# A pipelined convolution and attention kernel: a new order of calls on four engines, with a new plan of the PSUM work banks

## The edit

The lists of calls of TensorE, ScalarE, VectorE and GpSimd are put in another order in the fill, the turn and the drain. The DMA queue's list, the functions that are called and their operands stay as they are, and each engine does the same instructions as before. The plans of the four work banks follow the new order of TensorE's calls and give out other banks, so that a call may wait for another earlier user.

```diff
@@ -45,41 +45,42 @@
 
 
 BANK_PLAN = [
-    ("as", 0, 2), ("as", 1, 0), ("conv", 0, 1), ("as", 2, 0), ("conv", 1, 1), ("at", 0, 3), ("conv", 2, 0),
-    ("as", 3, 1), ("conv", 3, 2), ("at", 1, 3), ("at", 2, 1), ("conv", 4, 0), ("conv", 5, 3), ("at", 3, 2),
-    ("av", 0, 1), ("av", 1, 3), ("pv", 0, 0), ("up2", 0, 2), ("gn", 0, 0), ("pv", 1, 3), ("k", 0, 1), ("v", 0, 0),
-    ("qq", 0, 3), ("pj", 0, 1), ("kk", 0, 2), ("pv", 2, 0), ("up2", 1, 1), ("kk", 1, 0), ("q", 0, 2), ("qq", 1, 3),
-    ("v", 1, 1), ("vv", 0, 1), ("k", 1, 0), ("pv", 3, 2), ("q", 1, 0), ("vv", 1, 3), ("pj", 1, 2),
+    ("as", 0, 1), ("conv", 0, 0), ("as", 1, 1), ("as", 2, 0), ("conv", 1, 3), ("at", 0, 1), ("as", 3, 0),
+    ("conv", 2, 2), ("at", 1, 3), ("conv", 3, 0), ("at", 2, 2), ("conv", 4, 1), ("conv", 5, 2), ("at", 3, 0),
+    ("av", 0, 3), ("av", 1, 1), ("pv", 0, 0), ("gn", 0, 2), ("up2", 0, 3), ("pv", 1, 1), ("k", 0, 3), ("v", 0, 0),
+    ("pj", 0, 2), ("qq", 0, 1), ("kk", 0, 3), ("pv", 2, 0), ("up2", 1, 3), ("kk", 1, 1), ("q", 0, 2), ("v", 1, 3),
+    ("qq", 1, 0), ("k", 1, 2), ("pv", 3, 3), ("vv", 0, 0), ("q", 1, 1), ("pj", 1, 3), ("vv", 1, 0),
 ]
...
@@ -716,11 +717,11 @@
             def fill_program():
                 fold(0)
                 fold(1)
+                make_weights()
                 conv(0, 0)
                 conv(0, 1)
                 conv(0, 2)
                 conv(0, 3)
-                make_weights()
                 conv(0, 4)
...
             def turn_program(it):
@@ -814,137 +815,137 @@
                 scores(a, 1)
                 scores(a, 2)
                 local_scores(b, 0)
+                conv(c, 0)
                 local_scores(b, 1)
-                conv(c, 0)
                 scores(a, 3)
                 local_scores(b, 2)
                 conv(c, 1)
+                scores(a, 4)
                 local_probs_t(b, 0)
-                scores(a, 4)
+                local_scores(b, 3)
                 conv(c, 2)
-                local_scores(b, 3)
+                local_probs_t(b, 1)
                 conv(c, 3)
-                local_probs_t(b, 1)
-                scores(a, 5)
                 local_probs_t(b, 2)
                 conv(c, 4)
+                scores(a, 5)
+                scores(a, 6)
                 conv(c, 5)
                 local_probs_t(b, 3)
                 local_values(b, 0)
-                scores(a, 6)
                 local_values(b, 1)
                 values(a, 0)
                 scores(a, 7)
+                group_moments(b)
                 up2(c, 0)
-                group_moments(b)
                 values(a, 1)
                 k(c, 0)
                 v(c, 0)
+                output_projection(a, 0)
                 qq(b, 0)
-                output_projection(a, 0)
                 kk(b, 0)
                 values(a, 2)
                 up2(c, 1)
                 kk(b, 1)
                 q(c, 0)
+                v(c, 1)
                 qq(b, 1)
-                v(c, 1)
                 scores(b, 0)
-                vv(b, 0)
                 k(c, 1)
                 values(a, 3)
+                vv(b, 0)
                 q(c, 1)
+                output_projection(a, 1)
                 vv(b, 1)
-                output_projection(a, 1)
...
+                scores(B - 1, 3)
                 values(B - 2, 2)
-                scores(B - 1, 3)
                 scores(B - 1, 4)
                 values(B - 2, 3)
+                scores(B - 1, 5)
                 vv(B - 1, 0)
                 output_projection(B - 2, 1)
-                scores(B - 1, 5)
                 vv(B - 1, 1)
+                values(B - 1, 0)
                 scores(B - 1, 6)
                 scores(B - 1, 7)
-                values(B - 1, 0)
                 values(B - 1, 1)
+                probs_t(B - 1, 6)
                 output_projection(B - 1, 0)
-                probs_t(B - 1, 6)
                 probs_t(B - 1, 7)
                 values(B - 1, 2)
                 values(B - 1, 3)
...
@@ -1140,30 +1141,30 @@
 
             def fill_program():
                 row_2_first()
-                w1_hi_part()
-                scale_biases()
                 wc_hi_unit(5)
-                t_hi_part(0, 0)
                 wc_hi_unit(0)
                 wc_hi_unit(1)
+                t_hi_part(0, 0)
+                w_vp_part()
                 t_hi_part(0, 1)
                 wc_hi_unit(2)
+                w2_hi_part()
+                take(0, 0, 1)
                 wc_hi_unit(3)
-                take(0, 0, 1)
                 wc_hi_unit(4)
+                w1_hi_part()
                 t_hi_part(0, 2)
                 take(0, 2, 3)
+                scale_biases()
                 t_hi_part(1, 0)
-                w_vp_part()
...
@@ -1270,144 +1271,144 @@
                 exp(a, 1)
                 local_exp(b, 0)
                 take(c, 0, 1)
+                local_scale(b, 0)
                 local_exp(b, 1)
                 exp(a, 2)
-                local_scale(b, 0)
-                pt_pair(b, 0)
                 local_exp(b, 2)
                 local_scale(b, 1)
+                exp(a, 3)
+                local_exp(b, 3)
                 take(c, 2, 3)
-                exp(a, 3)
                 local_scale(b, 2)
+                pt_pair(b, 0)
+                exp(a, 4)
                 pt_pair(b, 1)
-                local_exp(b, 3)
-                exp(a, 4)
                 local_scale(b, 3)
                 pt_pair(b, 2)
                 exp(a, 5)
                 pt_pair(b, 3)
                 gelu(c, 0)
                 gelu(c, 1)
+                gelu(c, 2)
                 g_hi_part(c, 0)
-                gelu(c, 2)
                 gelu(c, 3)
                 g_hi_part(c, 1)
                 exp(a, 6)
+                g_hi_part(c, 2)
+                h_hi_half(c, 0)
+                xn_hi_half(b, 0)
                 a_part(a, 0)
-                h_hi_half(c, 0)
-                g_hi_part(c, 2)
-                xn_hi_half(b, 0)
                 a_part(a, 1)
+                xn_hi_half(b, 1)
                 g_hi_part(c, 3)
                 k_half(c, 0)
                 exp(a, 7)
+                kk_hi_half(b, 0)
                 qq_hi_half(b, 0)
-                kk_hi_half(b, 0)
-                xn_hi_half(b, 1)
                 a_part(a, 2)
                 kk_hi_half(b, 1)
+                q_half(c, 0)
                 h_hi_half(c, 1)
-                q_half(c, 0)
-                k_half(c, 1)
                 qq_hi_half(b, 1)
                 a_part(a, 3)
                 vv_half(b, 0)
                 exp(b, 0)
+                k_half(c, 1)
+                t_hi_part(d, 0)
                 q_half(c, 1)
-                t_hi_part(d, 0)
+                t_hi_part(d, 1)
                 vv_half(b, 1)
-                t_hi_part(d, 1)
                 t_hi_part(d, 2)
...
@@ -1542,15 +1543,15 @@
 
             def turn_program(it):
                 a, b, c, d = it, it + 1, it + 2, it + 3
-                residual(a, 0)
                 g_lo_part(c, 0)
                 g_lo_part(c, 1)
+                residual(a, 0)
                 inverse_deviation(b)
                 h_lo_half(c, 0)
                 xn_lo_half(b, 0)
+                xn_lo_half(b, 1)
                 g_lo_part(c, 2)
                 g_lo_part(c, 3)
-                xn_lo_half(b, 1)
                 h_lo_half(c, 1)
                 residual(a, 1)
                 differences(d)
...
@@ -1874,62 +1875,62 @@
             def fill_program():
                 diagonal(0)
                 diagonal(1)
+                row_2_rest()
                 x_turn(0, 0)
+                spread_bv()
                 x_turn(0, 1)
-                row_2_rest()
+                near_first()
                 transform_even(0)
-                near_first()
+                transform_two(0)
+                near_units()
+                far_units()
                 wc_lo_unit(5)
-                near_units()
-                transform_two(0)
                 wc_lo_unit(0)
                 wc_lo_unit(1)
-                far_units()
+                x_turn(1, 0)
+                wc_lo_unit(2)
+                x_turn(1, 1)
                 transform_ends(0)
-                wc_lo_unit(2)
                 wc_lo_unit(3)
-                x_turn(1, 0)
+                transform_even(1)
+                biases()
                 wc_lo_unit(4)
-                x_turn(1, 1)
-                spread_bv()
-                transform_even(1)
                 sum_and_difference(0, 1, 2, 1)
...
             def turn_program(it):
                 a, b, c, d = it, it + 1, it + 2, it + 3
@@ -2013,38 +2014,38 @@
                 local_mask_max(b, 0)
                 row_max(a, 2)
                 local_mask_max(b, 1)
+                local_rec(b, 0)
                 row_max(a, 3)
-                local_rec(b, 0)
+                halo_turn(b, 0)
                 local_mask_max(b, 2)
+                sum_and_difference(c, 1, 2, 1)
                 local_rec(b, 1)
```

(332 more changed lines are left out.)

130 lines of the change are left out of this document (62 added, 68 removed), and 47 rows, old and new, of tables (DRAIN_PLAN, FILL_PLAN).

## The program it belongs to

```python
# layer 0
perceived = depthwise_conv3x3(x, w_perc) + b_perc            # 3 filters for each channel
hid = gelu(einsum('bphw,dp->bdhw', perceived, w_up1) + b_up1)  # 256 hidden channels, exact gelu
h = x + einsum('bdhw,cd->bchw', hid, w_up2) + b_up2
q, k, v = split(h @ w_qkv.T + b_qkv)
scores = stack([(q * shifted(k, dy, dx)).sum(-1) for dy, dx in 3x3]) / sqrt(128)
x = h + sum(softmax(scores)[i] * shifted(v, i))              # 3x3 window, zero-padded borders
# layer 1
xn = group_norm(x, gamma, beta)                              # 8 groups, eps 1e-3
q, k, v = xn @ Wq + bq, xn @ Wk + bk, xn @ Wv + bv
attn = softmax(q @ k.T * 128 ** -0.5)                        # all 1024 pixels of an image
return xn + attn @ v @ Wp + bp
```

## Baseline

| what | before |
|---|---|
| median time of 3 executions | 996.41 us (995.68 to 997.42) |
| span of the profiled execution, first to last instruction | 992.4 us |
| TensorE busy | 949.7 us (96%) |
| VectorE busy | 790.2 us (80%) |
| ScalarE busy | 614.0 us (62%) |
| GpSimd busy | 358.9 us (36%) |
| mean granted TensorE clock, of full speed | 0.993 |
| TensorE busy in the first 50 us | 36.19 us |
| TensorE busy from 50 to 110 us | 51.10 us |
| TensorE busy in a 61 us stretch of the loop (293 to 354 us) | 60.62 us |
| TensorE busy in the last 42 us (950 to 992 us) | 31.71 us |

### Its profile

How to read it: one execution, slowest core, us unless ns; L and a number is a source line. 1 busy time by engine, 2 the same in 40 slices (tenths; PEclk the granted TensorE clock), 3 DMA queues, 4 the chain that set the end, 5 groups by cost and what they waited for, 6 DMA issues and landing times. The chain is left out here.

```text
span 992.4 us, 18592 instructions
## 1 busy us (share of the span) xinstructions
PE 949.7 (96%) x5572; PEld 846.4 (85%) x5572; DVE 790.2 (80%) x1594; ACT 614.0 (62%) x1252; POOL 358.9 (36%) x334
## 2 busy tenths in 40 slices
PE   4978999999999999999999999999999999999977
PEld 4967989888898988989898898989889898988766
DVE  6777977878787887978788787878879787898862
ACT  2576747666575675756667575666757466677432
POOL 4626143351514435152443515244351523431101
PEclk9999999999999999999999999999999999999999
DMA  5101654645466464646646455663746567356663
GB/s 98 23 0 44 192 138 160 183 138 178 113 219 157 140 182 136 185 118 212 169 130 178 135 189 128 201 180 116 190 126 191 137 190 188 119 170 216 189 221 96
DMA packets 170305, 150.71 MB, mean 152 GB/s; under 512 B 71584, under 2 KB 154016, under 8 KB 170272
## 3 DMA queue, kind: packets, MB, share of 16 engines
q1 hardware_dynamic: 169424, 149.90, 53.2%
q10 hardware_dynamic: 848, 0.39, 0.2%
HBM read 75.82 MB, written 74.45 MB: 151 GB/s over the span
## 5 line engine op out<-in xcount | busy, mean ns | idle before, releaser
L689 PE MATMUL work<-et,vv_t 128*128 128x256 f32 x1024 | 233.2, 381 | 0.0
L689 PEld LDWEIGHTS work<-et,vv_t 128*128 128x128 f32 x1024 | 192.1, 190 | 26.2
L1423 POOL TENSOR_TENSOR g_lo<-u,g_hi 128x512 fp32r<-128x512 f32 x60 | 76.4, 1285 | 304.9 <-ACT g_hi L988 304.9
L522 PE MATMUL work<-t_lo,wc_hi 128*128 128x256 f32 x576 | 170.5, 296 | 6.9 <-DVE wc_lo L1671 5.1
L1855 DVE STREAM_TRANSPOSE et<-e_by_keys 128x1024 f32<-128x1024 f32 x126 | 155.7, 1236 | 11.4 <-DMA e_by_keys<-e_blocks 10.4
L524 PE MATMUL work<-t_hi,wc_hi 128*128 128x256 f32 x576 | 163.1, 283 | 0.0
L523 PE MATMUL work<-t_hi,wc_lo 128*128 128x256 f32 x576 | 162.7, 283 | 0.0
L522 PEld LDWEIGHTS work<-t_lo,wc_hi 128*128 128x128 f32 x576 | 110.1, 191 | 8.8 <-issue 7.8
L523 PEld LDWEIGHTS work<-t_hi,wc_lo 128*128 128x128 f32 x576 | 110.2, 191 | 0.7
L524 PEld LDWEIGHTS work<-t_hi,wc_hi 128*128 128x128 f32 x576 | 109.6, 190 | 0.0
L1074 ACT ACTIVATE e<-ps_t,nm 128x1024 f32<-128x1024 f32 x63 | 70.2, 1114 | 47.0 <-DVE et L1855 35.7
(11 more groups left out here) (185 smaller groups left out, 2278.3 us busy)
## 6 DMA issues: line engine op xcount, KB each, us to landing
e_blocks<-e SPq DMA_DIRECT2D x126, 512.0 KB, 3.2
e_by_keys<-e_blocks SPq DMA_DIRECT2D x126, 512.0 KB, 4.5
x_in<-in_x SPq DMA_DIRECT2D x64, 128.0 KB, 5.2
out<-r_tok SPq DMA_DIRECT2D x32, 256.0 KB, 4.0
w_up_t<-in_L_conv_w_up SPq DMA_DIRECT2D x1, 384.0 KB, 4.5
const<-in_const ACTq DMA_DIRECT2D x1, 166.0 KB, 5.3
y<-in_L_conv_w_up ACTq DMA_DIRECT2D x1, 128.0 KB, 5.2
y<-in_L_conv_w_qkv SPq DMA_DIRECT2D x1, 128.0 KB, 4.4
```

What stands on the lines that cost most here:

```text
L522: te.matmul(dst, wh, xl, start=first, stop=False)
L689: mm = te.matmul(bank("pv", j, n)[:, 0:256], vv_t[:, kt, :], et[:, kt, pixels_], start=kt == 0, stop=kt == TILES - 1)
L1423: return pool.tensor_tensor(dst, full, hi, ALU.subtract)
```

## Measured

Faster: a run takes 0.66% less time than it did.

The kernel after takes 990.57 us (median of 5, 988.09 to 990.74); the kernel before takes 997.02 us beside it (median of 5, 995.68 to 998.67). The ratio is 0.9934, 95% interval 0.9918 to 0.995: faster by 0.66%, 6.45 us. The profiled execution of the kernel after took 990.74 us, and its span is 989.0 us.

What follows compares the result with a forecast made beforehand. The prediction took TensorE to bound the kernel, busy for 949.7 of 992.4 us. Its terms, -4.5 - 3.4 + 2.4 - 2.5 = -8 us, gave 988.4 us, range 979 to 998.5.

Steps and rivals of the forecast that it cites:

- a wait that goes: In the loop, `qq(b, 0)` waits 0.38 us a turn for GpSimd's `xn_lo`; its removal gains about 4.5 us over twelve turns.
- The changes of type: In each turn, changes from f32 to fp32r fall from 16 to 14; at 0.14 us each, 3.4 us gained in twelve.
- The thin margins: In the loop, `scores(b, 0)`, `k(c, 1)` and `values(a, 3)` come sooner behind their inputs; 0.2 us a turn, 2.4 us lost.
- The strongest way to the other side: New waits of 0.5 us a turn (6 us) and first `conv` 3 us later give 1000 us; slower had chance 0.13.
- Fill and drain: Outside the loop, shortened fill waits and a transpose put into a drain wait gain 2.5 us together.
- The worry that it named: In the fill, `make_weights` and `far_units` stand ahead of the first `conv`, whose wait may grow by some 3 us.
- the transposes that were to fill the wait ahead of `output_projection(B - 1, 0)`: In the drain, a transpose goes into this wait; part of the 2.5 us gain for fill and drain together.

## Review

### Why the prediction came close, and where it was wrong

The prediction was 988.4 us, 979 to 998.5, against 990.57 us measured. The direction came out, and for its first reason, a wait that goes. That the size came out too is luck: all four terms of its sum were off, and they made up for one another.

**The main cause.** The kernel is faster because TensorE, which bounds the loop, no longer stops in each turn ahead of `qq(b, 0)` for GpSimd's `xn_lo`. A turn went from 58.23 to 57.65 us and the loop of twelve from 699.8 to 692.3 us. It is shown by two runs: with only the output projection put ahead of `qq` (and two calls given other PSUM banks), a turn took 57.6 us and the loop 692.5 us; with only the group norm put earlier (its moments ahead of `up2` on TensorE, its variance ahead of `h_half` on VectorE) it took 57.6 us and 692.7 us. Each of these small swaps gives nearly the whole gain of the loop. The two remedies do not add, since there is one wait to remove. In the kernel before, the projection's input was there 0.96 us ahead of `qq`'s start, but its bank was still being read until 0.04 us behind it; so the projection fills the stop only with a place earlier in the list and another bank. The Trainium skill, "TensorE: Matmul & The Clock Gate", The mechanism, says that matmuls start and end strictly in program order. This case's traces agree for the starts: `v`, `qq`, the projection and `kk` start in the order of the list, before and after, and the 0.38 us of idle time ahead of `qq` went to no later call; no run shows a ready call that was held back there.

**The wait was undersized.** The prediction read 0.38 us a turn from the list of waits and made it 4.5 us over twelve turns. From start to start the stop cost 0.63 us (1.44 us from `v` to `qq` with it, 0.81 without), because matmuls are still shown as busy for 0.24 us after the next one could have started. A steady turn became 0.58 us shorter with the whole change and 0.6 with either swap alone. The first two turns gave 1.7 us together, since the second had another wait, 0.59 us for VectorE's `u`, that is gone too; it stood ahead of the stretch from which the list was taken. The loop's gain was 7.5 us.

**The changes of type cost nothing.** The prediction counted two changes from f32 to fp32r less in a turn and took 0.14 us for each, 3.4 us in all, because the first fp32r matmul behind `values` takes 0.42 us instead of 0.23. The last f32 pass ahead of it hands over 0.19 us early, so the pair costs what it costs elsewhere. With one change of type less and nothing else moved, the stretch concerned took 5.90 us as before, and a turn 58.22 to 58.29 us against 58.23. The term was zero: only one side of a boundary had been read.

**The thin margins held.** 2.4 us had been set aside for new waits ahead of `scores(b, 0)`, `k(c, 1)` and `values(a, 3)`. None appeared there; the loop has one wait left, 0.4 us ahead of a `local_scores` in its first turn. The rest of the new order costs at most 0.05 us a turn (57.65 us with the whole change, 57.6 with a single swap). The strongest way to the other side was also added up too high: with the two gains of the loop kept, 6 us of new waits and a first `conv` 3 us later give 997.5 us without any gain in fill and drain, not 1000.

**Fill and drain had the wrong sign together.** The prediction gave them a gain of 2.5 us. The fill became 4.4 us longer and the drain 0.3 us shorter in the profiled executions. By the medians the loss is smaller: 6.45 us were gained and 7.5 us in the loop, which leaves about 1 us. The worry that it named was small: `make_weights`, moved ahead, delayed the first `conv` by 3.7 us, but the last of that image by only 0.7, since its own 1.7 us no longer stood among them and more of them ran at the full clock. The loss came behind it. Of the 4.4 us 3.75 are busy time of TensorE for the same matmuls, and by the lengths of the calls 2.8 us lie in a stretch where the granted clock was at the lower of its levels for longer (0.82 of full speed from 75 to 100 us, against 0.93); which move brings that stays open. With the old fill under the new turn and drain the fill took 152.2 us again and the kernel 983.94 us, 12.2 us less than the kernel before beside it, where the whole change gave 6.45. In the drain the transposes that were to fill the wait ahead of `output_projection(B - 1, 0)` (0.7 us) waited themselves, 2.3 us for ScalarE's `e`; the longest wait before, 3.4 us ahead of `vv`, is gone. Two profiled executions with the new drain took 139.9 and 138.2 us, four with the old one 140.2 to 143.6: its sign was likely right, and its size is not settled.

The two profiled spans differ by 3.4 us only, the medians by 6.45. The span of the kernel before, 992.4 us, was at the short end: a kernel with the same fill and drain and equally long turns had a span of 994.6 us, with 2.2 us more in fill and drain.

### What to carry to other kernels

When one engine bounds a loop, look for the one call that stops it, and give it either ready work in front, with a PSUM bank that is free by then, or an earlier input; here one of the two was enough, and the second remedy for the same wait added nothing. Read what a wait costs from start to start with and without it, and read a boundary between two kinds of instruction on both sides before giving it a price. Change fill, turn and drain apart from each other: here a new fill took back 4.4 of the 7.5 us that the new turn had won, by the profiled executions.

### What the runs showed of the hardware

Executions differ in when TensorE falls to its lower clock. Two kernels with the same fill and drain, those with one swap each, took 151.8 and 153.2 us for the fill, at mean clocks of 0.97 and 0.96, and 140.2 and 143.6 us for the drain, at 0.98 and 0.97, while their steady turns agree within 0.06 us. So for changes of half a per cent the length of a steady turn tells more than the time of an execution: the medians of these two kernels are 3 us apart (990.51 and 987.48), their loops 0.2 us.
